# Weights' transfers and folds placed later, and plain products on PE around the first transposes

### What is the reference?

```python
x = x + dwconv7x7(ln_c(x), (w + rot90(w) + rot180(w) + rot270(w)) * 0.25)   # x: (16, 192, 32, 32)
t = to_tokens(x)                                                          # (16, 1024, 192)
def bitlinear(x, W, b):
    Wb = sign(W - mean of its group)              # 5 groups of rows; rows beyond them are zero
    y = x @ Wb.T + b
    return clip(y * 128 / (max|y| of the group of 3 images + 1e-5))   # images beyond 15: zero
h = gelu(bitlinear(ln_t(t), W1, b1))              # 192 -> 768
t = t + bitlinear(h, W2, b2)                      # 768 -> 192
x = from_tokens(t)
```

### Which lines change?

The sync engine issues the FFN weights' transfers after the first band's and after x has landed, no longer right behind x. GpSimd's folds wait, besides the weights, for DVE's last normalised column. PE gets plain 128x128x128 fp16 products with a unit matrix, whose result nobody reads: 44 before the wait for x's first part, 24 before the wait for its second, and 3 ahead of each of the last eight steps of transposes. A hundred products behind the second maximum, whose results nobody reads either, are removed.

```diff
+BUSY_START, BUSY_WAIT, BUSY_TURN = 44, 24, 3
...
@@ sync
-            for rows_of in (slice(0, RP1 // 16 * 16), slice(RP1 // 16 * 16, RP1)):
-                sp.dma_start(w1w[rows_of], f1[rows_of]).then_inc(ld_w, 16)
-            for rows_of in (slice(0, RP2 // 16 * 16), slice(RP2 // 16 * 16, RP2)):
-                sp.dma_start(w2w[rows_of], f2[rows_of]).then_inc(ld_w, 16)
             sp.wait_ge(st_ker, 16)
             for k in range(NU):
...
                     sp.dma_start(dst[:, :, c, :], band_source(k, c)).then_inc(ld_band[k % SLOTS], 16)
+                if k == 0:
+                    sp.wait_ge(ld_x[1], 16 * B)
+                    for rows_of in (slice(0, RP1 // 16 * 16), slice(RP1 // 16 * 16, RP1)):
+                        sp.dma_start(w1w[rows_of], f1[rows_of]).then_inc(ld_w, 16)
+                    for rows_of in (slice(0, RP2 // 16 * 16), slice(RP2 // 16 * 16, RP2)):
+                        sp.dma_start(w2w[rows_of], f2[rows_of]).then_inc(ld_w, 16)
@@ gpsimd
             pool.wait_ge(ld_w, 16 * WLOADS)
+            pool.wait_ge(xnV, W - sum(len(n) for n in (*NORM_ACT, *NORM_POOL)))
             n = 0
@@ tensor
+            def keep_busy(on, m, n, times, at=0):
+
+                for _ in range(times):
+                    t.matmul(bank[on][:, at:at + n], m[:, 0:P], m[:, 0:n], start=True, stop=True)
+
...
+            pe.wait_ge(consts, 6)
+            keep_busy(7, ident, P, BUSY_START, 2 * C)
             pe.wait_ge(ld_x[0], 16 * B)
             for j in range(8):
                 turn_first(j)
+            keep_busy(7, ident, P, BUSY_WAIT, 2 * C)
             pe.wait_ge(ld_x[1], 16 * B)
             for j in range(8):
                 turn_last(j)
             for j in range(8, W // 2):
                 pe.wait_ge(ev_x, j - 7)
+                keep_busy(j % 8, ident, P, BUSY_TURN, 2 * C)
                 turn_first(j)
                 turn_last(j)
...
-            flat = TT[:, :, :, :].rearrange("p i l n -> p (i l n)")
-            tail = bank[6]
-            pe.wait_ge(gtr, 2)
-            for _ in range(10):
-                t.matmul(tail[:, 0:P], flat[:, 0:P], flat[:, P:2 * P], start=True, stop=True)
...
-            for _ in range(10):
-                t.matmul(tail[:, 0:2 * P], flat[:, 0:P], flat[:, 0:P * 14:7], start=True, stop=True)
```

More of the change, by code:

```diff
@@ L944, in turn_w2 @@
                 last.then_inc(prep_t, 1)
-            def keep_busy(on, m, n, times):
-                for _ in range(times):
-                    t.matmul(bank[on][:, 0:n], m[:, 0:P], m[:, 0:n], start=True, stop=True)
             pe.wait_ge(consts, 7)
```

### Where does the old version spend its time?

How to read it: one execution, slowest core, us unless ns; L and a number is a source line. 1 busy time by engine, 2 the same in 40 slices (tenths; PEclk the granted TensorE clock), 3 DMA queues, 4 the chain that set the end, 5 groups by cost and what they waited for, 6 DMA issues and landing times.

```text
span 201.5 us, 4164 instructions; the slowest of 8 cores (195.6 to 201.5 us)
## 1 busy us (share of the span) xinstructions
PE 166.9 (83%) x1685; PEld 127.7 (63%) x1685; DVE 148.2 (74%) x312; ACT 120.5 (60%) x203; POOL 57.8 (29%) x84
## 2 busy tenths in 40 slices
PE   0066955179999999979997999999489999997992
PEld 0054445179999989979985667664235665655760
DVE  6764978724665655796778789989869999816993
ACT  2006686035436877985697498888699878413100
POOL 8800599993000000000307499000000000000950
PEclk9997558559999999987999799999999999999797
DMA  5999469906999999820000000000000000000346
GB/s 121 254 161 145 96 120 223 202 6 123 214 218 205 221 220 217 194 49 0 3 2 2 3 0 0 0 5 0 0 0 3 0 0 3 2 0 3 129 154 186
DMA packets 16505, 17.55 MB, mean 87 GB/s; under 512 B 2377, under 2 KB 14793, under 8 KB 16486
## 3 DMA queue, kind: packets, MB, share of 16 engines
q1 hardware_dynamic: 15030, 16.90, 39.0%
q10 hardware_dynamic: 1456, 0.38, 1.5%
HBM read 14.58 MB, written 2.70 MB: 86 GB/s over the span
## 4 chain that ended last, share of the span: by engine, by line
PE 56%; DVE 14%; ACT 12%; DMA 10%; SPq 2%; issue 2%; DVEq 2%; POOL 0%; POOLq 0%
PE psum L912 13%; PE psum L1035 11%; PE psum L1069 10%; DMA area<-x 6%; PE psum L1073 6%; DMA area<-kz_d 4%; DVE xn_words L607 4%; PE psum L929 4%; ACT XT L489 3%; DVE xn_words L862 2%; PE psum L872 2%; PE psum L876 2%; DVE XT L859 2%; PE psum L900 2%; ACT xn_words L396 2%; PE psum L1021 2%
## 5 line engine op out<-in xcount | busy, mean ns | idle before, releaser
L912 PE MATMUL psum<-XT,area 128*128 128x96 f16 x672 | 42.0, 222 | 1.8 <-DVE XT L632 1.3
L912 PEld LDWEIGHTS psum<-XT,area 128*128 128x128 f16 x672 | 40.7, 142 | 2.4 <-issue 1.6
L632 DVE TENSOR_TENSOR XT<-psum,XT 64x384 f16<-64x384 f32 x24 | 13.4, 558 | 21.9 <-ACT XT L410 21.5
L480 ACT ACTIVATE area<-psum,b1s 128x768 f32<-128x768 f32 x24 | 21.6, 901 | 6.3 <-PE psum L1035 5.4
L358 POOL TENSOR_TENSOR xn_words<-area,XT 64x512 f32<-64x512 f32 x3 | 7.7, 2593 | 60.8 <-ACT area L537 60.8
L752 DVE TENSOR_REDUCE am<-area 128x1 f32<-128x1536 f32 (+2 forms) x14 | 20.9, 1512 | 2.2 <-ACT area L480 2.1
L410 ACT ACTIVATE XT<-psum 64x384 f16<-64x384 f32 x24 | 11.9, 498 | 17.2 <-PE psum L900 16.9
L517 ACT ACTIVATE area<-area,gm 128x768 f32<-128x768 f32 x24 | 20.4, 923 | 1.4 <-DVE gm L799 1.4
L350 POOL TENSOR_SCALAR xn_words<-X,VR,SM 96x192 f32<-96x192 f32 x26 | 15.4, 687 | 11.5 <-DVE SM L730 11.5
L872 PE MATMUL psum<-identf,area 128*96 128x128 f32 x32 | 8.8, 419 | 11.4 <-DMA area<-x 11.4
L418 ACT ACTIVATE CO<-psum 128x384 f32<-128x384 f32 x24 | 11.6, 493 | 8.4 <-PE psum L912 8.2
(11 more groups left out here) (175 smaller groups left out, 361.6 us busy)
## 6 DMA issues: line engine op xcount, KB each, us to landing
area<-kz_d SPq DMA_DIRECT2D x48, 224.0 KB, 5.2
area<-x SPq DMA_DIRECT2D x3, 512.0 KB, 7.0
out<-XT SPq DMA_DIRECT2D x2, 512.0 KB, 2.6
area<-x SPq DMA_DIRECT2D x3, 256.0 KB, 10.0
out<-xn_words SPq DMA_DIRECT2D x3, 256.0 KB, 2.9
area<-w SPq DMA_DIRECT2D x1, 540.0 KB
area<-w SPq DMA_DIRECT2D x1, 480.0 KB
out<-XT SPq DMA_DIRECT2D x1, 384.0 KB, 2.5
```

The lines of the kernel that those rows point to most:

```text
L480: act.activation(Y2[s][:, m], m1p[c % 2], ACT.Identity, bias=b1s[:, m:m + 1], scale=1.0).then_inc(ev1, 1)
L632: v.tensor_tensor(out=halves(k, pair, 1), in0=turned4(pair), in1=halves(k, pair, 0), op=ALU.subtract) \
L912: last = t.matmul(o, BAND[k % SLOTS][:, 2 * g + pair, :, a], XT[:, k * UG + g, pair, :, a:a + H], start=(a == 0), stop=(a == KS - 1))
```

### How long did it take before?

| | |
|---|---|
| time, median of 2 runs | 202.69 us (202.12 to 203.27) |
| profiled execution | 203.43 us |
| its span on the slowest core, core 7 | 201.5 us |
| spans of the 8 cores | 195.6 to 201.5 us |
| mean granted TensorE clock, core 7 | 0.909 |
| PE busy | 166.9 us (83%) |
| DVE busy | 148.2 us (74%) |
| ACT busy | 120.5 us (60%) |
| GpSimd (POOL) busy | 57.8 us (29%) |
| chain that ended last, by engine | PE 56%, DVE 14%, ACT 12%, DMA 10% |

### Did it help?

The edit saved 4.7% of the run time.

The changed kernel takes 195.33 us (median of 11 runs, 192.91 to 207.4) beside 204.35 us for the kernel before on the same chips (median of 10, 202.12 to 206.23). The ratio is 0.9532, 95% interval 0.947 to 0.9593. The profiled execution has cores from 188.1 to 193.2 us, where before they had 195.6 to 201.5 us. Some runs, the slowest among them, were disturbed; the ratio leaves them out.

A forecast was written before the change was run, and what follows sets the result against it. Ahead of the convolution everything waits for the slowest of four loads: x, transposes, statistics with normalisations, weight band. 5.5 + 0.6 + 1.5 + 2 gives about 9.5 us at best; 8.5 off 202.7 gives 194.2 us, range 190.0 to 199.0.

The forecast's parts named there:

- Its largest term: Ahead of the convolution: with GpSimd's folds held back, DVE's five normalisations cost 1.5 to 2.5 us, saving 5 to 6 us.
- The bands and the moved weights: Queue of transfers: the diagonals' copy lands about 5 us earlier, the first band is in time, the folds' end hardly moves.
- x's landing: Load of x: without the weights' 1.1 MB beside it the second part lands some 2 us earlier; 0.6 us counted.
- The full clock at the first convolutions: First convolutions on PE, at granted clock 0.66 over 8.9 us: entered without the long idle, they give back 2 us.
- the way to 205 us: Slow side: clock stays at half, 92 products of 0.1 us lie on the path, bands behind the weights come late.
- The products at x and between the transposes: PE's transposes: at full clock a step takes about 0.65 us, DVE's statistics at 0.53 then bind; 1.5 us counted.
- The removed products at the tail: Behind the second maximum: the removed products stand beside DVE's last sums and cost nothing.

### Why the time came out as predicted, and which of its terms did not

**The main cause: GpSimd's folds no longer stand beside DVE's last normalisations.** The forecast was 194.2 us, within 190 to 199; measured were 195.33 us, a ratio of 0.9532. Its largest term, 5 to 6 us for five normalisations freed of the folds (GpSimd's halving of the FFN's weights), held with 5.2. With the folds' wait for DVE put into the old kernel and nothing else, the time fell to 195.78 us, ratio 0.9608 (0.9541 to 0.9675): most of the gain with one line. The five took 7.53 us on the old kernel's slowest core, 2.62 in the changed kernel and 2.08 with the wait alone, and the stage from the first of them to the convolution shrank from 9.7 to 4.6 us, mean over the cores. PE waited there for DVE's last column, 6.14 us on the old kernel's slowest core and 0.98 on the changed kernel's:

```profile
39.15 0.87 PE L900 MATMUL psum<-identf,xn_words 96*128 96x96 f32 x4 [6.14 <-DVE xn_words L607]
```

```profile
31.18 0.52 PE L913 MATMUL psum<-identf,xn_words 96*128 96x96 f32 x4 [0.98 <-DVE xn_words L611]
```

The source view of the old kernel (shortest, median and longest in ns) and its timeline show the mechanism:

```profile
L607 DVE TENSOR_SCALAR xn_words<-X,VR,SM x5: 791/1155/3339, 31.5 to 38.2; 96x192 f32<-96x192 f32 x5
```

```profile
32.23 3.34 DVE L607 TENSOR_SCALAR xn_words<-X,VR,SM 96x192 f32<-96x192 f32 x1
...
35.43 1.94 DVE L607 TENSOR_SCALAR xn_words<-X,VR,SM 96x192 f32<-96x192 f32 x1
35.46 1.69 POOL L329 TENSOR_TENSOR TT<-TT 51x720 f32<-51x720 f32 x1
```

One normalisation lasted 3.34 us, as long as the fold beside it (3.23 us), and the next 1.94 beside a fold of 1.69: each ended about 0.2 us behind its fold. With the wait the longest of the five was 0.92 us and the median 0.46, while that first fold took 3.25 us, no less than beside DVE. That is blocking of DVE for a whole instruction rather than sharing. The Trainium skill, page "SBUF — State Buffer", section "Who interferes with whom", says that DVE's second pair of ports is GpSimd's only one, that `tensor_scalar` can run in a mode that takes it, and that whoever issues first holds it for the whole instruction. The 3.34 us beside a fold of 3.23 agree with it, and that fold had begun 0.07 us before.

**The bands and the moved weights: half a miss.** The prediction had the table of kernel diagonals land about 5 us earlier, so that the first band would be in time. It landed 10.3 us earlier (5.0 us after its issue instead of 15.3), and for the convolution's start that was worth nothing: with the folds' wait alone the first band could be asked for only at 26.26 us, and PE still waited for DVE. Moving the transfers alone gave 0.9584 (0.9513 to 0.9656), the same gain as the wait, because the weights then land only after DVE has normalised and the folds are late by themselves. In the changed kernel the weights released the folds on five cores (4.10 us after GpSimd was free on the slowest) and DVE on three. Wait and move are two ways to one effect and don't add up: both together, without the new products and the tail's, gave 0.9592.

**x's landing: about as counted.** The prediction had x's second part land 2 us earlier and counted 0.6, as the products stand in that gap. Without the products ACT's first copy of x came 1.2 us earlier than in the old kernel (14.4 instead of 15.6), with them 0.4.

**The full clock at the first convolutions: mis-sized, and lost again.** The prediction counted 2 us. With the folds' wait alone the granted clock over the convolution's first 8.7 us was 0.80, where the old kernel had 0.66 over 8.9, and the convolution took 54.7 us instead of 55.8, so about 1 was there to have; in the changed kernel it took 55.6. The second band stands behind the weights in the queue. On the slowest core PE waited 1.99 us for it, on the others at most 0.45; the granted clock fell to 0.57 behind that wait, and the convolution took 58.8 us where the other cores had 54.1 to 55.6. That core set the profiled execution's end. The prediction named late bands only as the way to 205 us.

**The products at x and between the transposes: the step that failed.** The prediction let them hold the full clock, put a step of transposes (two columns and three products) at 0.65 us and counted 1.5 us, with DVE's statistics as the next limit. By its own numbers that doesn't follow, as 0.53 us a step for the statistics is less than 0.65. A step measured 0.83 us, and the sixteen steps took 7.8 instead of 9.0. DVE was the limit all the same: on the slowest core it waited only 0.16 and 0.38 us, for ACT, from its first statistics at 15.77 to its first normalisation at 28.42.

What the steps gained was lost again ahead of them. The first copy of x came 0.8 us later than without products: on the slowest core the first 44 took 4.85 us and ended at 11.6, and there and on five others the transposes followed with no wait, so x had been there. Without the products the changed kernel had 0.9592 (0.9521 to 0.9663) beside 0.9532 (0.947 to 0.9593), so their gain isn't shown. On three cores the steps without products took 0.70 us each, so the transposes alone had brought PE to the faster pace, and the products could only lengthen them; on two they took 0.98 (9.3 us for the sixteen). Put into the old kernel alone the products gave 1.0052 (0.9998 to 1.0106).

What the prediction gave as the way to the slow side, half the clock with the products on the path, does happen where x is late: in the changed kernel with the weights right behind x, three cores waited 1.55 to 2.23 us for x behind the 24 products, had a granted clock of 0.50 to 0.58 from 18 to 24 us, and took 11.2 to 11.3 us for the sixteen steps.

**The removed products at the tail: wrong, by a little.** The prediction said they cost nothing. In every profiled core that has them, of the old kernel and of the one with the folds' wait alone, DVE's last sums to the end take 16.0 to 16.3 us; in every profiled core of four kernels without them, 15.5 to 15.7. Taken out of the old kernel alone they left 1.0082 (0.9921 to 1.0244), too wide for half a microsecond; the cost stands on the traces.

**The sum: near, and in part by luck.** Of the 8.2 us in the cores' mean span, 5.2, 0.4, 1.2 and 0.2 lie where the prediction had counted 5.5, 0.6, 1.5 and 2. Another 0.5 at the tail and 0.8 between the convolution and the first product lie where it had counted nothing, and they stand in for most of the clock's missing 1.8.

**What stays open.** Of those 0.8 us between the convolution and the first product: four of the eight cores took 15.3 to 15.4 us there before and four 14.0, and all took 13.9 to 14.0 after. Core 0 before was granted 0.67 of the clock from 106 to 110 us, core 1 before 1.00. With the folds' wait alone all cores took 13.9 to 14.0 too; why it removes this was not tried. How much the changed kernel loses with the weights right behind x again is open too: its ratio was 0.9632 (0.956 to 0.9703), and the means of all its runs and the old kernel's give 0.970.

### What carries over to other kernels?

When one DVE instruction of five lasts as long as the GpSimd instruction beside it, move GpSimd's work behind DVE's before anything else; here one wait was worth most of a change of four parts. Two edits that both delay the same work don't add up, so price them together. Products that keep PE's clock must end when the data comes: too early and the clock falls with the products as dead weight on each step, too late and they are themselves the wait. Where the kernel's own work brings the clock up, as on three cores here, they aren't needed at all.

### What did the runs show of the hardware?

**A granted clock of 1.00 in a window early in the span isn't always PE's speed.** In the changed kernel the window from 6.70 to 11.40 us shows a clock of 1.00, and so does the one from 13.40 to 14.80:

```profile
6.70:11.40 4.70, 4.61 (x44) 4.63 (x45) 3.58 (x10) 0.00 (x0) 2.96 (x3) 1.00 0.97 245
...
13.40:14.80 1.40, 1.40 (x26) 1.33 (x23) 0.73 (x2) 0.00 (x0) 0.00 (x0) 1.00 0.30 95
```

But the 44 products took 4.85 us, 0.110 each, and the 24 identical ones 1.50 us, 0.063 each. The old kernel's first sixteen transposes took 3.43 us under a reading of 1.00 where the changed kernel's took 2.13. In the changed kernel without its products core 0 took 0.98 us a step under a reading of 1.00 from 16.2 to 24.0 us, the old kernel's slowest core 0.97 under 0.50. So PE can work at the pace of the lower level under a reading of 1.00, and the duration of one instruction shows it.

**Products of PE whose result nobody reads slowed DVE and GpSimd.** With the hundred products beside them, DVE's sum over 128x1024 took 3.06 us and GpSimd's three took 7.70 us on the old kernel's slowest core; with these products alone taken out, 2.85 and 7.36 us. Which resource they share was not tried.
